# The first pair of x on a queue of its own, other matmuls ahead of the first product, and the last product summed and stored bank by bank

**Profile.** One profiled execution on the slowest core, in us unless ns is written; L12 is line 12 of the kernel. 1 busy time (PEld: TensorE's weight loads), 2 busy tenths in 40 slices (PEclk: granted clock), 3 DMA queues, 4 the chain that ended last, 5 costly groups with the idle time before them and its releaser, 6 DMA issues.

```text
span 1002.9 us, 12344 instructions
## 1 busy us (share of the span) xinstructions
PE 992.4 (99%) x4776; PEld 820.0 (82%) x4776; DVE 742.5 (74%) x574; ACT 391.4 (39%) x349; POOL 33.9 (3%) x55
## 2 busy tenths in 40 slices
PE   8999999999999999999999999999999999999997
PEld 6888888888887888888898888888888888888886
DVE  2877877998866889675446888789985859877641
ACT  6563563443344333331055544543433532423110
POOL 1600000000000000000100000000000000000011
PEclk9999999999999999999999999999999999999999
DMA  9022035025014001324311211521330230031012
GB/s 348 9 85 106 1 142 193 21 93 182 1 42 143 25 1 63 149 103 170 125 43 42 84 42 38 215 85 32 118 145 2 84 127 0 1 106 42 1 63 105
DMA packets 22985, 84.68 MB, mean 84 GB/s; under 512 B 2690, under 2 KB 6802, under 8 KB 17042
## 3 DMA queue, kind: packets, MB, share of 16 engines
q1 hardware_dynamic: 20450, 75.24, 20.8%
q0 software_dynamic: 2400, 8.41, 2.2%
q10 hardware_dynamic: 80, 0.26, 0.1%
HBM read 75.51 MB, written 8.39 MB: 84 GB/s over the span
## 4 chain that ended last, share of the span: by engine, by line
PE 98%; issue 1%; DMA 0%; DVEq 0%; DVE 0%; POOLq 0%; POOL 0%; SPq 0%
PE banks L638 31%; PE banks L639 31%; PE banks L640 31%; PE banks L734 3%; PE banks L699 2%; PE banks L717 1%; DMA cond_sb<-cond_t_in 0%; PE banks L746 0%; PE banks L760 0%; DVE r L1000 0%; DVEq L454 0%; POOLq L1137 0%; POOL out_t L621 0%; DVEq L457 0%; SPq L462 0%
## 5 line engine op out<-in xcount | busy, mean ns | idle before, releaser
L638 PE MATMUL banks<-s_hi,t_hi 128*128 128x512 f32 x1360 | 531.5, 391 | 0.0
L639 PE MATMUL banks<-s_lo,t_hi 128*128 128x512 f32 x1360 | 529.4, 389 | 0.0
L640 PE MATMUL banks<-s_hi,t_lo 128*128 128x512 f32 x1360 | 529.1, 389 | 0.0
L638 PEld LDWEIGHTS banks<-s_hi,t_hi 128*128 128x128 f32 x1360 | 255.2, 188 | 56.3 <-issue 3.6
L640 PEld LDWEIGHTS banks<-s_hi,t_lo 128*128 128x128 f32 x1360 | 255.3, 188 | 53.5
L639 PEld LDWEIGHTS banks<-s_lo,t_hi 128*128 128x128 f32 x1360 | 255.3, 188 | 52.3
L1000 DVE TENSOR_TENSOR r<-banks,r 128x1024 f32<-128x1024 f32 x92 | 111.5, 1219 | 100.3 <-PE banks L640 95.7
L902 DVE TENSOR_TENSOR t_lo<-w,t_hi 128x1024 fp32r<-128x1024 f32 x132 | 156.5, 1218 | 7.0 <-ACT t_hi L832 7.0
L813 ACT CAST s_hi<-st 128x2048 fp32r<-128x2048 f32 x40 | 76.5, 1913 | 197.7 <-PE banks L640 145.0
L832 ACT CAST t_hi<-w 128x1024 fp32r<-128x1024 f32 x132 | 133.3, 1048 | 50.4 <-PE banks L640 50.4
L813 ACT CAST s_hi<-r 128x2048 fp32r<-128x2048 f32 x34 | 65.0, 1913 | 203.3 <-PE banks L640 178.3
(11 more groups left out here) (63 smaller groups left out, 358.2 us busy)
## 6 DMA issues: line engine op xcount, KB each, us to landing
w<-w_up_in SPq DMA_DIRECT2D x16, 1024.0 KB, 4.8
w<-w_base_in SPq DMA_DIRECT2D x10, 1024.0 KB, 4.8
w<-w_down_in SPq DMA_DIRECT2D x8, 1024.0 KB, 5.2
r<-x_t_in SPq DMA_DIRECT2D x8, 1024.0 KB, 6.2
w<-w_lin_in SPq DMA_DIRECT2D x8, 1024.0 KB, 5.4
out_t<-r POOLq DMA_DIRECT2D x16, 512.0 KB, 3.2
we<-w_expin_in SPq DMA_DIRECT2D x10, 512.0 KB, 4.6
st<-x_pairs_in SPq DMA_DIRECT2D x8, 512.0 KB, 7.2
```

What stands on the lines that cost most here:

```text
L638: pe.matmul(out, w_hi, x_hi, start=start, stop=False, skip_group_check=True)
L639: pe.matmul(out, w_hi, x_lo, start=False, stop=False, skip_group_check=True)
L640: return pe.matmul(out, w_lo, x_hi, start=False, stop=stop, skip_group_check=True)
```

**Starting point.**

- time, median of 3 runs: 1003.94 us (1003.42 to 1004.28)
- time of the profiled execution: 1004.58 us
- its span: 1002.9 us
- TensorE (PE) busy: 992.4 us, 99%
- weight loads (PEld) busy: 820.0 us, 82%
- VectorE (DVE) busy: 742.5 us, 74%
- ScalarE (ACT) busy: 391.4 us, 39%
- Pool busy: 33.9 us, 3%
- mean granted TensorE clock: 0.998
- chain of waits: PE 98%, issue 1%

**Reference program.**

```python
y = einsum('bct,bcd->bdt', x, cond_weights[i])         # 64x64 for each sequence
a, g = split(einsum('bsk,mk->bsm', y, w12) + b12, 2)
x = x + einsum('bsm,nm->bsn', silu(a) * g, w3) + b3
z = x @ W + (x @ lora_A[i]) @ lora_B[i]
base = einsum('bsi,oi->bso', z, W_org)
coef = softmax(einsum('bk,ek->be', z.mean(1) @ Wq.T, keys) / sqrt(128))
x = x + base + einsum('be,bser,ero->bso', coef, einsum('bsi,eir->bser', z, down), up)
```

**Modification.** The first pair of `x` is loaded from ScalarE's queue instead of SyncE's, and the half of the condition weights that went by ScalarE's queue goes by SyncE's, where both halves now come ahead of the other pairs. VectorE first fills 640 columns of an unused block with ones, and TensorE runs three matmuls of 128 rows by 512 columns on them (before: two of 64 rows on zeros), before it waits for the zeros. The last product's four banks are added one by one, each as soon as its own group is complete, and SyncE stores each of them by its own transfer of 256 KB; Pool's two stores of that product are gone.

```diff
--- before.py
+++ after.py
@@ -25,7 +25,7 @@
 KE = E * ER // P
 NCOND = 16
 
-WARM = 2
+WARM = 3
 KEY = 128
 SCORE_SCALE = 1.0 / (S * KEY ** 0.5)
 
@@ -199,6 +199,8 @@
 def dve_own(n):
 
     kind, i = kind_of(n), PRODUCTS[n][1]
+    if n == LAST:
+        return [[("add one", n, g) for g in groups_of(j)] for j in range(2)]
     if kind == "exp" or kind == "expup" and i == 3:
         return [dve_half(n, 0), dve_half(n, 1)]
     return [dve_half(n, 0), []]
@@ -300,13 +302,15 @@
         lora_b_sb = r[:, 8, :].rearrange("p (t m) -> p t m", t=TILES)
         lora_a_sb = r[:, 9, :].rearrange("p (t k c) -> p t k c", t=TILES, k=K)
         a_raw = r[:, 8, :].rearrange("p (t n) -> p t n", t=TILES)
+
+        ones = r[:, 5, 0:P + TN]
         t2_sb = we[:, 2:4, :].rearrange("p b n -> p (b n)")
 
         idx_loaded = sem("idx_loaded")
         cond_loaded = sem("cond_loaded")
         small_loaded = sem("small_loaded")
         wq_loaded = sem("wq_loaded")
-        mix_zeroed = sem("mix_zeroed")
+        ones_made, mix_zeroed = sem("ones_made"), sem("mix_zeroed")
         consts_made, masks_made = sem("consts_made"), sem("masks_made")
         mix_made = [sem("mix_made0"), sem("mix_made1"), sem("mix_made2")]
         x_loaded = [sem(f"x_loaded{c}") for c in range(PAIRS)]
@@ -333,7 +337,7 @@
         max_done, bias_done, exp_done = sem("max_done"), sem("bias_done"), sem("exp_done")
         inv_done, rows_done = sem("inv_done"), sem("rows_done")
         coef_full, coef_ready = sem("coef_full"), sem("coef_ready")
-        stored = [sem(f"stored{b}") for b in range(4)]
+        stored, stored_last = [sem(f"stored{b}") for b in range(4)], sem("stored_last")
 
         def first_block(h, own):
             return (0 if h == 0 else 4) if own else (4 if h == 0 else 0)
@@ -532,8 +536,9 @@
                     rows = slice(b % BT * RANK, (b % BT + 1) * RANK)
                     sp.dma_start(lora_b_sb[rows, b // BT, :], lora_b[v]).then_inc(b_gathered, 16)
 
-            sp.dma_start(cond_sb[S:P, :, :], cond_t).then_inc(cond_loaded, 16)
-            for c in range(4):
+            for j in range(2):
+                sp.dma_start(cond_sb[j * S:(j + 1) * S, :, :], cond_t).then_inc(cond_loaded, 16)
+            for c in range(1, 4):
                 load_x(0, c)
             load_w(0, "11")
             for c in range(4, PAIRS):
@@ -585,8 +590,12 @@
                     for c in range(4, PAIRS):
                         load_x(h + 1, c)
                     load_w(s + 1, "12")
+            for g in range(4):
+                sp.wait_ge(summed, SUM_AT["add one", LAST, g])
+                sp.dma_start(out_t[4 + g, :, TOK:TOK + TN], group_block(LAST, g)).then_inc(stored_last, 16)
             for b in range(4):
-                sp.wait_ge(stored[b], HALVES * 2 * 16)
+                sp.wait_ge(stored[b], (2 if b == 1 else 4) * 16)
+            sp.wait_ge(stored_last, 4 * 16)
 
         def pool_engine(pool):
             pool.wait_ge(idx_loaded, 16)
@@ -624,7 +633,7 @@
                 pool.wait_ge(b_gathered, (h + 1) * BH * 16)
                 pool.tensor_tensor(lora_b_sb[:, 1, 0:4 * P], lora_b_sb[:, 1, 0:4 * P], lora_b_sb[:, 1, 4 * P:],
                                    ALU.subtract).then_inc(b_diffed, 1)
-                for u in range(4):
+                for u in range(4 if h == 0 else 3):
                     store(h, u, 0)
                     store(h, u, 1)
 
@@ -761,9 +770,10 @@
                                          start=True, stop=True)
                     last.then_inc(coef_full, 1)
 
+            pe.wait_ge(ones_made, 1)
+            for _ in range(WARM):
+                pe.matmul(banks[:, 7, :], ones[:, 0:P], ones[:, P:P + TN], start=True, stop=True)
             pe.wait_ge(mix_zeroed, 2)
-            for _ in range(WARM):
-                pe.matmul(banks[0:S, 7, :], mix[0:S, 0, S:P], mix[0:S, :, S:P], start=True, stop=True)
             for n in range(LAST + 1):
                 s, i = PRODUCTS[n]
                 h, kind = STAGES[s]
@@ -794,7 +804,7 @@
                         route(n, g)
 
         def scalar_engine(act):
-            act.dma_start(cond_sb[0:S, :, :], cond_t).then_inc(cond_loaded, 16)
+            act.dma_start(x_pair(0), x_pairs[0]).then_inc(x_loaded[0], 16)
             act.wait_ge(idx_loaded, 16)
             make_mixing(act, act.copy, 0, [(1, 1)])
 
@@ -901,6 +911,7 @@
             def lo(out, value, hi):
                 return dve.tensor_tensor(out, value, hi.bitcast(F32), ALU.subtract)
 
+            dve.memset(ones, 1.0).then_inc(ones_made, 1)
             dve.memset(mix[0:S, :, S:P], 0.0).then_inc(mix_zeroed, 1)
             dve.memset(mix[S:P, :, 0:S], 0.0).then_inc(mix_zeroed, 1)
             dve.wait_ge(idx_loaded, 16)
@@ -998,6 +1009,11 @@
                         elif i in (1, 5, 6):
                             dve.wait_ge(summed, SUM_AT["add", n - {1: 1, 5: 2, 6: 4}[i], at])
                         dve.tensor_tensor(half_block(n, at), half_banks(n, at), half_block(n, at),
+                                          ALU.add).then_inc(summed, 1)
+                    elif op == "add one":
+                        dve.wait_ge(group_done, GROUP_AT[n, at])
+                        dve.wait_ge(summed, SUM_AT["add", phase_of(h, "exp", ENDS[UP_TO_BLOCK[i]]), at // 2])
+                        dve.tensor_tensor(group_block(n, at), banks[:, bank_of(n, at), :], group_block(n, at),
                                           ALU.add).then_inc(summed, 1)
                     elif op == "addb":
                         dve.wait_ge(group_done, GROUP_AT[n, at])
```

**Estimate beforehand.** The prediction took TensorE to bound the kernel, with time to win only at its two ends. About 1.4 us at the start and 1.4 at the end sum to 2.8: 1003.94 - 2.8 = 1001.1 us, range 1000.2 to 1002.4.

**Outcome.** Change in run time: -0.21%.

The changed kernel takes 1001.12 us (median of 10, 1000.82 to 1002.01) against 1003.26 us for the kernel before in the same comparison (median of 10, 1002.64 to 1004.28). The ratio is 0.9979, 95% interval 0.9970 to 0.9987: faster by 2.1 us, 0.2%. The prediction said 1001.1 us.

What follows compares the result with a forecast made beforehand.

Steps and rivals of the forecast that it cites:

- TensorE bounds the kernel and only its two ends can be won: Whole kernel: 98% of the chain of waits is on TensorE; its 10.5 us of idle time lies at the two ends.
- A start shorter by 1.4 us: Start: the first large product begins near 23.7 us instead of 25.03, a gain of about 1.4 us.
- `s_lo`, the low part of the first mixed tokens: Start: the first large product also needs it; ready at 23.70 us, perhaps 0.3 earlier when ScalarE's copies start sooner.
- The `x` of the fifth pair of sequences (pair 4) at about 16.3 us: Start: pair 4 still queues behind the same bytes, arriving at about 16.3 us; four pairs at 1.83 us end near 23.6.
- The price of a cold TensorE: First half of the mixing: 64 records take 9.45 us, the next 64 only 7.31; about 2 us, most of it removed.
- The end, 1.4 us: After the last product: a smaller last sum, SyncE's hardware queue and half the bytes save 1.4 us together.
- The sum over one bank: End: adding one bank instead of two takes about half of 1.22 us, saving 0.6.
- the hand-over from the sum to the store: End: SyncE's hardware queue should save about the 0.64 us hand-over to Pool.
- a little more: End: the last transfer, with half the bytes, saves a little beyond the hand-over; no separate figure was given.
- The rival: Start: condition weights land 2 to 3 us later, no gain there, 0.5 at the end: 1003.4 us; within 0.2% had 0.23.

**Why the prediction was right in its sum and wrong in its parts.**

The main cause of the gain is the new end. With only the end changed, the kernel takes 1001.29 us, 1.84 us less than the 1003.13 of the kernel before in the same comparison (ratio 0.9985, 0.9976 to 0.9994). The new start alone takes off nothing (1003.23 us, ratio 1.0002, 0.9993 to 1.0011). The prediction had 1.4 us for each.

- **TensorE bounds the kernel and only its two ends can be won: right.** From the first large product to the last sum it is 972.3 us in the profiles of before, of the changed kernel and of the six variants in which a part of the change was taken out.
- **A start shorter by 1.4 us, the first large product at 23.7 instead of 25.03: wrong.** The new start gained nothing, and three steps failed. The first took one profiled execution for the kernel: its first large product began at 25.03 us, but that execution lay 1.3 us above the median, and its end was as long as that of the kernel with only the start changed (5.61 and 5.55 us). With the start untouched and only the end changed, the profiled start was 24.01; the median of before stands for an estimated 23.7. The time that was forecast for that product was about right (23.53 in the profile of the changed kernel); only, the kernel before was typically near it too.
- **`s_lo`, the low part of the first mixed tokens, which the first large product needs, perhaps 0.3 us earlier as ScalarE's copies start sooner: the second step that failed.** In the profiles VectorE began it 0.23 us earlier (21.18 for 21.41), but ScalarE's copies started later. Both halves of the condition weights now go by SyncE's queue while 512 KB of `x` come by ScalarE's, and ScalarE's first copy of the mixing matrices begins at 7.23 us where it began at 5.6. The rest of ScalarE's work up to the high part `s_hi` follows with hardly a pause, so TensorE idles for 1.27 us until `s_lo` is there. With the queues put back and all else as changed, ScalarE begins at 5.70, the first large product at 22.00 instead of 23.53, and the kernel takes 999.56 us. The queue change thus costs 1.6 us; the matmuls on ones ahead of the mixing, worth 1.7 us with the queues of before (1001.29 to 999.56), are what pays for it.
- **The `x` of the fifth pair of sequences (pair 4) at about 16.3 us, so that TensorE ends the mixing, its first products, near 23.6: the third.** In the changed kernel TensorE began that pair at 14.95 without a wait and was through with the mixing near 22.3. The forecast 23.7 was nearly met all the same because `s_lo` was not ready before 23.47.
- **The price of a cold TensorE, about 2 us in the first half of the mixing: right.** With the three matmuls on ones the first 64 mixing records took 7.22 us instead of 9.45; with the two on zeros put back, 9.67. In the trace of before the granted clock rose to full speed at 13.2 us, in that of the changed kernel at 7.7, just ahead of the mixing. The Trainium skill, "TensorE: Matmul & The Clock Gate", Part 1, says that the array runs at one of two clocks, 1.2 or 2.4 GHz. The traces agree: in the kernel whose last product was stored in two halves by SyncE, the granted clock reads 0.50 where six mixing records touch a microsecond and 1.00 where twelve do.
- **The end, 1.4 us: too small, by the traces 2.3.** The sum over one bank saved 0.53 (1.22 to 0.69 us; 0.6 forecast) and the hand-over from the sum to the store 0.6 (0.64 to 0.02; 0.64 forecast). The term that was mis-sized is the transfer, left at "a little more": it gave another 1.1 us or so. First bytes come 0.8 us after SyncE's issue instead of 1.3 after Pool's, and 256 KB take 0.8 us where 512 took 1.4. The Trainium skill, "DMA: Bandwidth & Descriptors", Specifications, puts the first byte at about 1 us on Pool's path and 0.6 on SyncE's. The order agrees with the traces, where the times from the issue are longer: 1.1 to 1.3 us by Pool, 0.8 to 0.9 by SyncE.
- **The rival**, that the condition weights share a queue, land 2 to 3 us later and leave nothing at the start, named what happened: the wait for them ended at 7.11 us instead of 5.48, 1.6 us later, `s_lo` began 1.5 us later than with the queues put back, and the start gained nothing. Whether the shared queue or the `x` beside it delayed them was not separated. Its price of 0.5 us for the end was far too low.

That the sum came to 1001.1 us is luck: three errors cancelled. The start was over-read by 1.4 us; the end was under-read, by 0.4 in the medians and 0.9 in the traces; and the time from which the gain was subtracted, 1003.94 us, was the median of three runs, 0.7 us above the 1003.26 of ten. That the end alone and the start alone do not add exactly to the whole (1.84 + 0 against 2.1) is within their intervals. Why the kernel before starts a microsecond apart in two executions was seen as a clock that rose later (13.2 us, and 11.3 with only the end changed); how its start is spread over all its timed runs was not traced.

**What to carry to other kernels.**

Before a gain of one microsecond is read off a single trace, compare that execution's time with the median: an excess belongs to some stretch of the trace, and a part of the change that removes that stretch has won nothing. A load that gets a queue of its own can delay the load that had that queue (here the condition weights, by 1.6 us): follow every consumer of the load that was moved, here ScalarE's copies, and not only the one that is helped. At the end of a kernel the last store counts in full, so try a smaller last piece (here 1.2 to 1.6 us) and a queue with a shorter way to its first byte (here 0.8 to 1.1 us).

**What the runs showed of the hardware that was not expected.**

- Matmuls ahead of the first product do not keep their effect for any length of idleness. With 0.54 us of idle time between the ones and the mixing (the changed kernel), with 0.89 (only the start changed) and with 1.62 (Pool storing the four banks) the mixing ran at full rate from its first record. With the last product stored in two halves by SyncE the condition weights landed at 7.97 us, the gap grew to 2.43 us, and the mixing began at half rate. With the two matmuls on zeros, and 1.61 us idle after them, it began at half rate too. These are single executions. The profile with the two halves, in windows of 1 us on the mixing line (window, its length, PE busy with the count of records, granted clock, DMA share, GB/s):

```profile
8.00:9.00 1.00, 0.41 (x2) 0.71 1.03 414
9.00:10.00 1.00, 1.00 (x6) 0.50 1.05 418
...
12.00:13.00 1.00, 1.00 (x12) 1.00 0.93 385
```

- The granted clock, the figure before the DMA share, is 0.50 there, as the count of records says: it had risen to full speed at 5.0 us, in the ones, fell to half at 8.4 after TensorE had been idle since 6.2, and rose again at 11.8. In the other traces the clock's records begin with its rise: at 13.2 us in the kernel before, 11.3 with only the end changed and 12.6 with the zeros put back, but between 4.9 and 7.7 in the four other kernels with the ones. Ahead of that first record a window prints 1.00 although only six or seven mixing records touch a microsecond; there the spacing of the records tells the clock and the printed figure does not.
- The time at which the condition weights land in SyncE's queue differed between executions of the same start, and `s_lo` moved with it. ScalarE's wait for them ended at 7.11 us in the changed kernel, at 7.45 with only the start changed and at 7.97 with the two halves; `s_lo` began at 21.18, 21.53 and 22.05, and the first large product at 23.53, 23.88 and 24.42.
